# Opening of an attention and feed-forward layer: one-row constants spread over 128 rows, the key product placed among the dummy products, and a new order behind the first fold

### What does this kernel compute?

```python
# per sequence: S, HID = 256, 256; NH, NOPE, ROPE, DV, LORA = 16, 128, 64, 128, 64
q = x @ Wq.T                                # 16 heads of 192 = 128 nope + 64 rope
ckv = x @ Wkva.T                            # 64 compressed + 64 rope columns
kv = rms_norm(ckv[..., :64], norm_weight) @ Wkvb.T
q_pe = q_pe * cos + rotate_half(q_pe) * sin
k_pe = k_pe * cos + rotate_half(k_pe) * sin
scores = einsum(concat(q_nope, q_pe), concat(k_nope, k_pe)) * SCALE
attn = softmax(where(causal, scores, min))
x = layernorm(x + (attn @ v).reshape(S, -1) @ Wo.T)
x = layernorm(x + (silu(x @ w_gate.T) * (x @ w_up.T)) @ w_down.T)
```

### What does the change do?

The ones and the spread row become 128 rows high, with zeros in all rows of `row` but the first, so the sum is unchanged. The dummies are 12 before the spread product, 5 between it and the key product, and 5 behind the key product. The queries of pair 0 move behind the transposes of `ckv`, with the copies of ScalarE and VectorE that belong to them; the low part of fold 0 moves behind `c_ready`, and GpSimd makes the inverse root of the mean square ahead of the rope parts of pair 0.

```diff
--- before.py
+++ after.py
@@ -46,7 +46,8 @@
 WA_K, WA_PE, WA = 2 * HID, 2 * HID + 2 * LORA, 2 * HID + 2 * LORA + NC * 2 * ROPE
 
 HALF = ROPE // 2
-AT_SIN, AT_NORM, AT_SAME, AT_SWAP, LINE = ROPE, 2 * ROPE, 2 * ROPE + LORA, 3 * ROPE + LORA, 4 * ROPE + LORA
+AT_SIN, AT_NORM, LINE = ROPE, 2 * ROPE, 2 * ROPE + LORA
+ROW_SAME, ROW_SWAP, ROW = LORA, LORA + ROPE, LORA + 2 * ROPE
 
 WB_O, WB = 2 * LORA, 2 * LORA + 2 * HID
 
@@ -66,11 +67,12 @@
         warm = sb("warm", [P, S], F32R)
         ident = sb("ident", [P, P])
         mask = sb("mask", [P, 2 * P])
-        ones = sb("ones", [1, P])
+        ones = sb("ones", [P, P])
         line = sb("line", [1, LINE])
+        row = sb("row", [P, ROW])
         cs_sq = sb("cs_sq", [1, 2 * ROPE])
         cs_prod = sb("cs_prod", [1, ROPE])
-        spread = sb("spread", [P, LINE - AT_NORM])
+        spread = sb("spread", [P, ROW])
         k_raw, k_swap = (sb(n, [P, NT, ROPE]) for n in ("k_raw", "k_swap"))
         mhalf = sb("mhalf", [P, 2])
 
@@ -130,8 +132,8 @@
         stored = sem("stored")
         zeroed, ident_ready, mask_ready, mhalf_ready, warm_ready = (
             sem(f"{n}") for n in ("zeroed", "ident_ready", "mask_ready", "mhalf_ready", "warm_ready"))
-        line_products, line_ready, spread_done, spread_ready, k_swapped = (
-            sem(n) for n in ("line_products", "line_ready", "spread_done", "spread_ready", "k_swapped"))
+        row_products, row_ready, spread_done, spread_ready, k_swapped = (
+            sem(n) for n in ("row_products", "row_ready", "spread_done", "spread_ready", "k_swapped"))
         ckv_done, ckv_ready, ssq_ready, msq_ready, rms_ready, c_ready = (
             sem(n) for n in ("ckv_done", "ckv_ready", "ssq_ready", "msq_ready", "rms_ready", "c_ready"))
         kt_done, kt_hi_ready, kt_lo_ready, xt_hi_ready, xt_lo_ready = (
@@ -353,11 +355,11 @@
 
 
             pe.wait_ge(warm_ready, 1)
-            keep_busy(14, t_ps[0])
-            pe.wait_ge(line_ready, 1)
-            nc.tensor.matmul(spread_ps[:, 0:LINE - AT_NORM], ones[:, :], line[:, AT_NORM:], start=True, stop=True)\
+            keep_busy(12, t_ps[0])
+            pe.wait_ge(row_ready, 1)
+            nc.tensor.matmul(spread_ps[:, 0:ROW], ones[:, :], row[:, :], start=True, stop=True)\
                 .then_inc(spread_done, 1)
-            keep_busy(14, t_ps[0])
+            keep_busy(5, t_ps[0])
             pe.wait_ge(wkva_loaded, 16)
             pe.wait_ge(xt_loaded, 16)
             for t in range(NT):
@@ -365,14 +367,15 @@
                     last = nc.tensor.matmul(ckv_ps[:, t * P:(t + 1) * P], xt[:, c, t * P:(t + 1) * P], wkvat[:, c, :],
                                             start=(c == 0), stop=(c == NC - 1))
             last.then_inc(ckv_done, 1)
+            keep_busy(5, t_ps[0])
             fold_a(0)
             fold_a(1)
-            queries(0)
             pe.wait_ge(c_ready, 1)
             pe.wait_ge(ident_ready, 1)
             for t in range(NT):
                 last = nc.tensor.transpose(kt_ps[:, t * P:(t + 1) * P], ckv[:, t, :], ident[:, :])
             last.then_inc(kt_done, 1)
+            queries(0)
             queries(1)
             fold_a(2)
             pe.wait_ge(kt_lo_ready, 1)
@@ -474,7 +477,7 @@
                 copy(chunk_of(ff_hi, j), raw_of(j)).then_inc(gu_hi_ready, 1)
 
 
-            act.dma_start(line[:, 0:AT_SAME], line_in).then_inc(line_loaded, 16)
+            act.dma_start(line[:, :], line_in).then_inc(line_loaded, 16)
             act.wait_ge(xt_loaded, 16)
             copy(xt_hi[:, :, :], xt[:, :, :]).then_inc(xt_hi_ready, 1)
             act.wait_ge(ckv_done, 1)
@@ -486,10 +489,10 @@
                 .then_inc(ckv_ready, 1)
             fold_hi(0)
             fold_hi(1)
-            q_parts(0)
             act.wait_ge(kt_done, 1)
             copy(kt[:, :], kt_ps[:, 0:P])
             copy(kt_hi[:, :], kt_ps[:, 0:S]).then_inc(kt_hi_ready, 1)
+            q_parts(0)
             q_parts(1)
             fold_hi(2)
             for h in range(2):
@@ -596,33 +599,35 @@
 
             nc.vector.memset(warm[:, :].bitcast(F32), 0.0).then_inc(warm_ready, 1)
             nc.vector.memset(ones[:, :], 1.0)
+            nc.vector.memset(row[:, :], 0.0).then_inc(row_products, 1)
             dve.wait_ge(line_loaded, 16)
-            tt(cs_sq[:, :], line[:, 0:2 * ROPE], line[:, 0:2 * ROPE], ALU.mult).then_inc(line_products, 1)
-            tt(cs_prod[:, :], line[:, 0:ROPE], line[:, AT_SIN:AT_NORM], ALU.mult).then_inc(line_products, 1)
-
-            dve.wait_ge(line_products, 2)
+            tt(cs_sq[:, :], line[:, 0:2 * ROPE], line[:, 0:2 * ROPE], ALU.mult).then_inc(row_products, 1)
+            tt(cs_prod[:, :], line[:, 0:ROPE], line[:, AT_SIN:AT_NORM], ALU.mult).then_inc(row_products, 1)
+
+            dve.wait_ge(row_products, 3)
+            nc.vector.tensor_copy(row[0:1, 0:LORA], line[:, AT_NORM:LINE])
             for k in range(2):
                 at, other = k * HALF, ROPE + (1 - k) * HALF
-                tt(line[:, AT_SAME + at:AT_SAME + at + HALF], cs_sq[:, at:at + HALF], cs_sq[:, other:other + HALF], ALU.add)
+                tt(row[0:1, ROW_SAME + at:ROW_SAME + at + HALF], cs_sq[:, at:at + HALF], cs_sq[:, other:other + HALF],
+                   ALU.add)
             for k in range(2):
-                last = tt(line[:, AT_SWAP + k * HALF:AT_SWAP + (k + 1) * HALF], cs_prod[:, HALF:], cs_prod[:, 0:HALF],
+                last = tt(row[0:1, ROW_SWAP + k * HALF:ROW_SWAP + (k + 1) * HALF], cs_prod[:, HALF:], cs_prod[:, 0:HALF],
                           ALU.subtract)
-            last.then_inc(line_ready, 1)
+            last.then_inc(row_ready, 1)
             dve.wait_ge(xt_hi_ready, 1)
             low(xt_lo[:, :, :], xt[:, :, :], xt_hi[:, :, :]).then_inc(xt_lo_ready, 1)
             dve.wait_ge(spread_done, 1)
-            nc.vector.tensor_copy(spread[:, :], spread_ps[:, 0:LINE - AT_NORM]).then_inc(spread_ready, 1)
+            nc.vector.tensor_copy(spread[:, :], spread_ps[:, 0:ROW]).then_inc(spread_ready, 1)
             dve.wait_ge(ssq_ready, 1)
             nc.vector.tensor_scalar(msq[:, :], ssq[:, :], 1.0 / LORA, RMS_EPS, ALU.mult, ALU.add).then_inc(msq_ready, 1)
 
             dve.wait_ge(ckv_ready, 1)
             dve.wait_ge(spread_ready, 1)
             for k in range(2):
-                swap = spread[:, AT_SWAP - AT_NORM:AT_SWAP - AT_NORM + HALF].unsqueeze(1).broadcast_to([P, NT, HALF])
+                swap = spread[:, ROW_SWAP:ROW_SWAP + HALF].unsqueeze(1).broadcast_to([P, NT, HALF])
                 tt(k_swap[:, :, k * HALF:(k + 1) * HALF], k_raw[:, :, (1 - k) * HALF:(2 - k) * HALF], swap, ALU.mult)
-            same = spread[:, AT_SAME - AT_NORM:AT_SWAP - AT_NORM].unsqueeze(1).broadcast_to([P, NT, ROPE])
+            same = spread[:, ROW_SAME:ROW_SWAP].unsqueeze(1).broadcast_to([P, NT, ROPE])
             tt(ckv[:, :, LORA:P], k_raw[:, :, :], same, ALU.mult).then_inc(k_swapped, 1)
-            fold_lo(0)
             dve.wait_ge(k_swapped, 1)
             tt(ckv[:, :, LORA:P], ckv[:, :, LORA:P], k_swap[:, :, :], ALU.add)
             dve.wait_ge(rms_ready, 1)
@@ -630,10 +635,11 @@
                 last = stt(ckv[:, t, 0:LORA], ckv_ps[:, t * P:t * P + LORA], rms[:, t:t + 1], spread[:, 0:LORA], ALU.mult,
                            ALU.mult)
             last.then_inc(c_ready, 1)
+            fold_lo(0)
             fold_lo(1)
-            q_low(0)
             dve.wait_ge(kt_hi_ready, 1)
             low(kt_lo[:, :], kt_ps[:, 0:S], kt_hi[:, :]).then_inc(kt_lo_ready, 1)
+            q_low(0)
             q_low(1)
             fold_lo(2)
             for h in range(2):
@@ -736,10 +742,10 @@
             pool.wait_ge(zeroed, 2)
             nc.gpsimd.affine_select(out=mask[:, P:2 * P], in_=mask[:, P:2 * P], compare_op=ALU.is_ge, fill=MASKED,
                                     base=0, pattern=[[-1, P]], channel_multiplier=1).then_inc(mask_ready, 1)
-            rope_parts(0)
             pool.wait_ge(msq_ready, 1)
             pool.wait_ge(mhalf_ready, 1)
             nc.gpsimd.tensor_tensor(rms[:, :], msq[:, :], mhalf[:, :], ALU.pow).then_inc(rms_ready, 1)
+            rope_parts(0)
             rope_parts(1)
             rope_parts(2)
             rope_parts(3)
```

### Where does the old version spend its time?

How to read it: one execution, slowest core, us unless ns; L and a number is a source line. 1 busy time by engine, 2 the same in 40 slices (tenths; PEclk the granted TensorE clock), 3 DMA queues, 4 the chain that set the end, 5 groups by cost and what they waited for, 6 DMA issues and landing times.

```text
span 88.1 us, 1850 instructions; the slowest of 8 cores (85.9 to 88.1 us)
## 1 busy us (share of the span) xinstructions
PE 81.9 (93%) x638; PEld 73.9 (84%) x638; DVE 53.0 (60%) x188; ACT 44.6 (51%) x147; POOL 34.0 (39%) x70
## 2 busy tenths in 40 slices
PE   4999999999999999999999999999899999999900
PEld 4979999997996989979798856789788999999800
DVE  2340093548475967859677886773651699884550
ACT  4120245484949795968859796361021344651000
POOL 5005089024578365290702415000289990000220
PEclk9999999999999999999999999999999999999999
DMA  1979988999784964019140600150000000000011
GB/s 54 156 288 319 315 222 189 245 295 335 239 224 126 257 180 155 1 37 283 74 148 1 207 32 0 43 195 7 0 0 0 0 0 7 0 4 0 0 60 60
DMA packets 4027, 10.47 MB, mean 119 GB/s; under 512 B 433, under 2 KB 1074, under 8 KB 4018
## 3 DMA queue, kind: packets, MB, share of 16 engines
q1 hardware_dynamic: 4016, 10.36, 41.4%
q10 hardware_dynamic: 2, 0.00, 0.0%
HBM read 10.09 MB, written 0.26 MB: 118 GB/s over the span
## 4 chain that ended last, share of the span: by engine, by line
PE 75%; ACT 8%; DVE 8%; issue 3%; POOL 1%; POOLq 1%
PE t_ps L253 8%; ACT prob L455 6%; PE t_ps L298 5%; PE a_ps L262 5%; PE o_ps L313 5%; PE b_ps L323 4%; PE q_ps L246 3%; PE q_ps L248 3%; PE q_ps L247 3%; PE s_ps L287 3%; PE s_ps L423 2%; PE t_ps L424 2%; PE s_ps L424 2%; PE t_ps L428 2%; PE s_ps L428 2%
## 5 line engine op out<-in xcount | busy, mean ns | idle before, releaser
L713 POOL TENSOR_SCALAR prob<-prob,rrow 128x128 f32<-128x128 f32 (+1 forms) x32 | 13.2, 430 | 20.6 <-DVE rrow L564 20.5
L455 ACT ACTIVATE prob<-prob,nmax 128x128 f32<-128x128 f32 (+1 forms) x32 | 14.2, 443 | 4.9 <-DVE nmax L557 4.9
L726 POOL TENSOR_TENSOR rstd<-vareps,mhalf 128x1 f32<-128x1 f32 x4 | 2.2, 551 | 20.8 <-DVE vareps L590 20.8
L557 DVE CUSTOM_DVE_ANT_0 prob<-s_ps,mask 128x128 f32<-128x128 f32 (+1 forms) x32 | 9.6, 354 | 0.1
L246 PE MATMUL q_ps<-xt_hi,a_hi 128*128 128x256 f32 x28 | 8.0, 287 | 0.1
L247 PE MATMUL q_ps<-xt_lo,a_hi 128*128 128x256 f32 x28 | 7.9, 282 | 0.0
L248 PE MATMUL q_ps<-xt_hi,a_lo 128*128 128x256 f32 x28 | 7.9, 282 | 0.0
L253 PE MATMUL t_ps<-warm 128*128 128x256 f32 x28 | 6.7, 427 | 1.2 <-DVE warm L597 1.2
L253 PEld LDWEIGHTS t_ps<-warm 128*128 128x128 f32 x28 | 6.1, 328 | 1.6 <-DVE warm L597 1.2
L262 PE MATMUL a_ps<-wa_raw 128*128 128x64 f32 x56 | 7.1, 271 | 0.0
L262 PEld LDWEIGHTS a_ps<-wa_raw 128*128 128x128 f32 x56 | 7.1, 196 | 0.0
(11 more groups left out here) (148 smaller groups left out, 241.5 us busy)
## 6 DMA issues: line engine op xcount, KB each, us to landing
wa_raw<-wa_dram SPq DMA_DIRECT2D x8, 448.0 KB, 6.4
ff_raw<-wff_dram SPq DMA_DIRECT2D x6, 512.0 KB, 5.3
wb_raw<-wb_dram SPq DMA_DIRECT2D x8, 320.0 KB, 4.4
xt<-xt_dram SPq DMA_DIRECT2D x1, 256.0 KB, 3.2
x_res<-x_dram SPq DMA_DIRECT2D x1, 256.0 KB, 4.5
out_dram<-y SPq DMA_DIRECT2D x2, 128.0 KB, 1.9
wkvat<-wkva_dram SPq DMA_DIRECT2D x1, 128.0 KB, 2.0
line<-line_dram ACTq DMA_DIRECT2D x1, 0.8 KB
```

Source lines behind the costliest of these rows:

```text
L455: last = nc.scalar.activation(prob[:, i, h, cols], prob[:, i, h, cols], ACT.Exp, bias=nmax[:, i, h, t:t + 1], scale=-1.0, accum_out=rowsum ...
L557: last = nc.vector.tensor_tensor_reduce(out=prob[:, i, h, cols], in0=s_ps[h][:, cols], in1=mask[:, (1 - t) * P:2 * P], scale=-SCALE, scala ...
L713: last = nc.gpsimd.tensor_scalar(prob[:, i, h, cols], prob[:, i, h, cols], rrow[:, i, h, t:t + 1], 1.0, ALU.mult, ALU.mult)
```

### What were the times without the change?

| what | us |
|---|---|
| time, median of 3 (range) | 89.86 (89.69 to 89.88) |
| profiled execution, its own time | 89.87 |
| its span, slowest core (6) | 88.1 |
| spans of cores 0 to 7 | 87.2, 87.5, 85.9, 87.3, 87.7, 87.8, 88.1, 87.9 |
| busy: PE, DVE, ACT, POOL | 81.9, 53.0, 44.6, 34.0 |

### What happened to the run time?

Change in run time: -2.2%.

The changed kernel takes 0.9778 of the time before (95% interval 0.9761 to 0.9794), that is about 2.0 us less. The median of all six is 88.70 against 89.69 before, 1.0 us less.

The account below looks back on a forecast made before the run. TensorE was taken to run gapless from 1.18 us, so a shorter opening moves the end. First scores at about 14.3 us against 16.3 gain about 2.0 us, capped by the weight blocks: 87.8 us, range 87.0 to 88.7.

Parts of the forecast that it names:

- one early core shows the future: Opening on TensorE: core 2, clock up around the one-row product, finishes at 85.9 us instead of 88.1; taken as natural experiment.
- TensorE has no real gap to the end: Whole span: TensorE runs without a real gap from 1.18 us, so shortening its opening should move the end.
- The first scores: After two query groups of 1.42 us and a fold of 0.85: scores start about 14.3 us, against 16.3.
- The cap: Start of the kernel: weight blocks then hold it, so no more than about 2.0 us of gain is granted.
- Nine dummies fewer: Dummies ahead of the key product: nine less are 2.2 us at 240 ns each.
- The new order: GpSimd rope parts of pair 0 behind the power: 9.3 plus 1.15 is 10.5 us, just in time for the queries.
- xt is there at 4.4: Input of the key product: xt ready at 4.4 us, before five dummies end at 6.2.
- near 5 to 8 us on every core: TensorE opening: filling the sparse stretch raises the clock then, one dense stretch earlier than now (9 to 10.4 us).
- The danger named: Weight blocks: shorter lead with waits makes a new gap, clock rises late, pair 0's late parts hold queries; 90.5 us, slower 0.04.

### Why was the prediction right, and where it was not?

**The main cause.** The gain comes from the one product that spreads the constants, made 128 rows high: with that edit alone the kernel took 87.9 us against 89.8 before (0.9787), which is all but 0.1 us of what the whole change brings. With one row it stood between two dense stretches of dummies. In the three traces with the one-row product TensorE's clock rose from 1.2 to 2.4 GHz only at 8.3 to 10.4 us on 18 of 24 cores (8.8 to 10.4 us on seven of eight before the change); in the five traces with 128 rows it rose at 4.1 to 7.3 us on 39 of 40. These times are the first entries of the traces' clock records, and the pace of like products changes there. Between the slowest core before and a slow core with the dense product alone, the key product fell from 1.71 to 0.89 us and the 14 dummies in front of it from 3.29 to 2.69. A dummy takes 240 ns before the rise and about 120 after it, and on the eight cores of the one execution before the rise came between 4.5 and 10.4 us. The Trainium skill, TensorE: Matmul & The Clock Gate, section What's actually happening, says that the throttled clock is the default, that sustained activity releases it, and that the moment varies from run to run, since the monitor does not start with the kernel. The traces agree with that section in the halved pace at the start and in a moment that varies, here from core to core as well.

**The reading that one early core shows the future was right.** The prediction took core 2, which happened to have its clock early (span 85.9 us instead of 88.1), as the model for all, and forecast 87.8 us, 2.0 us less; the shorter executions took 87.66 to 88.02. The change does little for the luckiest cores (85.1 us before, 84.6 after); it makes the unlucky ones rare: 73 of 112 cores before, by their spans, and 4 of 48 after. Since the slowest of eight sets the time, and each of 14 executions before had at least two of them, all took 89.6 to 90.1 us. (The prediction's premise that TensorE has no real gap to the end holds to about 80 us; in the last 8 us it is busy for 3.6. The gain came through all the same.)

**The first scores were forecast at 14.3 us and came at 14.06** (16.32 before; core 6 in both). The cap was named rightly too: the second weight block holds the second fold, which starts at 8.6 to 9.7 us, on five cores of eight, so that earlier work in front of it brings little more.

**Nine dummies fewer were put at 2.2 us; as a lead that is about right, as a gain it is not.** With the new dummy counts alone the key product started 2.35 us earlier (eleven dummies fewer stand ahead of it in all), but the kernel took 89.14 us (0.9923), only 0.7 us less: the clock still rose at 8.3 to 10.2 us on five of eight cores. The lead and the clock are two ways to the same 2 us: with the clock early the weight blocks are met already, and the lead adds 0.1. The forecast came out because it capped the sum at these blocks.

**The new order was booked as just in time, and is worth nothing.** With it undone the kernel took 87.8 us, the same. Where the queries of pair 0 waited longest, GpSimd's rope part, made behind the power, held them 0.33 us.

**"xt is there at 4.4" and a clock "near 5 to 8 us on every core" were wrong for some cores.** The time of the input x was that of one core: ScalarE begins to copy it between 3.6 and 6.2 us on the eight cores before, where 14 dummies hid the difference. With the shorter lead the key product waits for it on three cores of the profiled execution, 0.80 us until about 6.6 us on the worst. There the clock rose only at 10.5 us, behind the key product, and the span was 87.4 us. That the wait broke the dense stretch as the one-row product had done is the likely reason, seen on one core; the other two had their clock before the wait ended.

**The danger named, a new gap at the weight blocks, came true in half of the executions.** The prediction meant that a shorter lead with waits would make a new gap and the clock rise late, and priced it, together with late parts of pair 0, at 90.5 us. What came was mostly a clock that rose early and fell again: it costs 1.8 us and ends at 89.4 to 89.7, at or just under the time before (89.7). A core that had its clock at 4.2 us stood idle 1.30 us before its folds, ran at 0.50 of the clock from 11.0 to 14.4 us and ended at 87.6. The Trainium skill, TensorE: Matmul & The Clock Gate, section HAM oscillation — how this bites in real kernels, tells of waits for transfers between groups of products, after which the array is throttled again, and of much longer waits than these. The trace agrees in the order of events, and by its measure 1.30 us in two pieces, and 1.04 us in another execution, can stand ahead of a fall. With dummies put into these waits no core of 24 fell, and the time was 88.5; with the wait lengthened, three executions of four took 89.05 to 89.64. Counted over all six executions the change is worth 1.0 us, not 2.0, and the median of 88.70 stands at the upper end of the range. That it does not stand beyond it is luck: with one more such execution among the six it would have been above 89.

**What stays open.** One row differs from 128 in two ways, in how much of the array works and in time: the one-row product takes 0.93 us with 0.22 and 0.44 us idle around its weight loads, the other 0.64 with none. Which of the two kept the clock down was not separated. How much idle time costs the clock, and when, is open: cores that waited 1.04 and 1.30 us lost it and others that waited 1.48 and 1.50 us kept it. How often a core loses its clock was not settled either; it happened to 1 of 32 cores with the dense product alone, and with the old order and the new dummies none of 32 did, too few to say that the order matters there.

### What carries over to other kernels?

Judge the opening by the pace of like instructions and not by the clock column, and on every core: if one core is faster than the rest, find what luck gave it and make that certain for all. Keep sparse and idle pieces out of a filler, up to the first steady work; when you shorten it, look at the latest arrival of the inputs over all cores, since each profiled core that lost its clock had stood idle for weight blocks, 1.0 to 1.6 us in all. Where two remedies end at the same wait, measure each alone before adding them.

### What was not expected of the hardware?

- The clock column read 1.00 through an opening that ran at half pace (240 ns a dummy, 120 later); it showed 0.50 only where the clock fell again. The trace's clock record begins with the rise, and the column reads 1.00 ahead of its first entry. So the mean clock of a core does not show a late rise: the slowest core before, whose clock rose at 10.4 us, has 1.000.
- A plain f32 product over one row takes longer than over 128 rows of the same width: 0.93 against 0.64 us for 192 columns, with pauses of 0.22 and 0.44 us of the weight side around it.
- The clock fell behind idle time of 1.30 us in two pieces, 1.3 us after PE was busy again, and on another core behind 1.04 us in two pieces; it stayed low for 3.4 us of unbroken work each time.
